# Expert tiles of an 8-expert layer in two parts, the first among the last stages of attention

## The chip, the cores and the metric

The kernel runs on one core of a Trainium2 chip. The metric is the device time of one execution in microseconds; the median of three runs stands for a kernel. TensorE does matmuls and transposes, VectorE, ScalarE and GpSimd the elementwise work, SyncE and also ScalarE and GpSimd issue DMAs. Each engine works through its own instructions in order and waits on semaphores.

## The reference

For 32 batches of 128 tokens with 128 features (float32):

```python
x = x + tanh(g_xattn[0]) * cross_attention(x, ctx)    # 16 heads of 64, 77 keys + 1 null key
x = x + tanh(g_ffn[0]) * conv_ffn(norm(x))            # quantized, depthwise conv, 512 wide
x = x + tanh(g_xattn[1]) * depool(norm(x), ctx)
h = norm(x)
gate = h @ Wg                                         # 8 experts, each token takes its 2 best
for k in (0, 1):
    e = expert[token, k]
    x += tanh(g_ffn[1]) * weight[token, k] * (relu(h @ W1[e] + b1[e]) @ W2[e] + b2[e])
```

W1 is 128 x 512 and W2 is 512 x 128 for each of 8 experts. There are 4096 tokens, so 8192 rows pass through an expert.

## The kernel before

**Attention and what follows it** is a software pipeline of slots. `program` calls `slot(g, k, q, b, s)` on every engine; batch b takes four slots, q = 0 to 3, and slot s = 4b + q. Batch b is in its attention in slots 4b to 4b + 3; its convolution, depool and gate follow in the slots of b + 2, b + 3 and b + 4. In slot (b + 4, q = 3) the two experts of each token of batch b are turned into row numbers (`row_of`), with `so_far` the running count of rows per expert, and in the first two slots of b + 5 GpSimd scatters the normalized tokens with their result row number to `xe_d` in memory, sorted by expert (line 566). Slots 128 to 143 (b = 32 to 35) only empty the pipeline.

**Between the stages.** After slot 143 TensorE sums the counts (`n_done`, line 838). VectorE makes from them the number of tiles of 128 rows per expert, rounded up, and for each tile its start row and its expert (`tile_at`, lines 1335 to 1354). SyncE and ScalarE write 128 pad rows behind each expert's rows (`pad_experts`, lines 304 to 308); SyncE waits for pads and scatters and loads tiles. The 4.5 MB of expert weights go to SBUF into `G`, which attention reads up to slot 127.

**The tiles.** There are TILES = 64 + 8 = 72. For tile i:
- SyncE loads xt, four buffers; `load_tile` (line 440) waits until tile i − 4 was transposed (`xT_out`) and its row ids copied (`out_id`).
- TensorE's `tile(i)` (line 849) does eight matmul instructions h(i) (line 855, 4 chunks), the transpose of tile i + 1 (line 847), and eight y(i − 2) (line 865).
- ScalarE copies the transposed rows (line 1006) and applies relu to h (line 1012).
- VectorE's `tile(i)` (line 1371) copies W1 of tile i + 1 (`take_weight`, line 1369; it first loads the expert's number into a register), W2 of tile i − 1 (line 1377), waits for y(i − 2) and adds b2 into ye (line 1383), and copies the row ids of tile i − 1 to row_out (line 1388).
- GpSimd's `put` (line 574) scatters ye to `ye_d` (line 579).

**The end.** When all ye have landed, ScalarE fetches the two results of each token, 512 KB for four batches, into two buffers in turn (lines 1028, 1032); VectorE multiplies and adds them (line 1406, eight instructions for four batches), and SyncE stores 256 KB to out (line 456).

Of the kernel before, what the change touches and what calls it, by code (L numbers as in the profile page):

```python
# [7 lines left out]
F32 = mybir.dt.float32  # L8
# [35 lines left out]
def build(nc, a, out):  # L44
# [18 lines left out]
    TILES = 2 * B * S // 128 + E  # L63
# [12 lines left out]
    with ctx:  # L76
# [132 lines left out]
        at_most = ffn[0:1, :, :].rearrange("p a n -> p (a n)")[:, 0:TILES * E].rearrange("p (t e) -> p t e", e=E)  # L209
        at_most_n = ffn[0:1, :, :].rearrange("p a n -> p (a n)")[:, TILES * E:2 * TILES * E].rearrange("p (t e) -> p t e", e=E)  # L210
        tile_f = ffn[0:1, :, :].rearrange("p a n -> p (a n)")[:, 2 * TILES * E:2 * TILES * E + 6 * TILES].rearrange("p (i t) -> p i t", i=6)
# [12 lines left out]
        with ExitStack() as first:  # L224
# [13 lines left out]
        yg = pads[:, :, :].rearrange("p t d -> p (t d)")[:, 0:4 * GB * D].rearrange("p (i b k d) -> p i b k d", i=2, b=GB, k=2)  # L238
# [6 lines left out]
        POS = T2[:, 128:128 + E]  # L245

# [36 lines left out]
            h_out w1_in w2_in hbT_in y_out ye_in ye_st0 ye_st1 ye_st2 ye_st3 pads_ready id_ready out_id got0 got1""".split()  # L283
# [19 lines left out]
        def pad_experts(eng, experts):  # L303

            eng.wait_ge(m["rows_known"], 1)
            for e in experts:
                at = eng.value_load(pad_row[0:1, e:e + 1], min_val=0, max_val=E * CAP - 128)
                eng.dma_start(xe_d[bass.ds(at, 128), :], pads[:, e, :]).then_inc(m["padded"], 16)
# [43 lines left out]
        def _(sp):  # L352
# [47 lines left out]
            def slot(g, k, q, b, s):  # L400
# [10 lines left out]
                if q == 0:  # L411
                    if 4 <= b + 9 < CT_LAST:
                        need(sp, m["cT_done"], b + 8)
                        sp.dma_start(rows[:, (k + 1) % 2, :], a["ctx_2048"][(b + 9) % B]).then_inc(ld_rows[(k + 1) % 2], 16)
                    if valid(b - 1):
                        need(sp, m["hp_ready"], b - 2)
                        sp.dma_start(patch[:, (k + 1) % 2, :], a["ctx_2048"][b - 1]).then_inc(ld_patch[(k + 1) % 2], 16)

# [4 lines left out]
            sp.wait_ge(m["s_done"], 4 * B)  # L423
            sp.dma_start(eW1[:, :, 0:FF], a["L1_ffn_W1"].rearrange("e p f -> p e f")).then_inc(ld["moe"], 16)
            sp.dma_start(eW2, a["L1_ffn_W2"].rearrange("e (c p) d -> p e c d", p=128)).then_inc(ld["moe"], 16)
            sp.dma_start(b2r, a["L1_ffn_b2"].partition_broadcast(128)).then_inc(ld["moe"], 16)
            for e in range(E):
                sp.dma_start(eW1[:, e, FF:FF + FFC], a["L1_ffn_b1"][e].rearrange("(c p) -> p c", p=128),
                             allow_slow_non_contiguous=True).then_inc(ld["moe"], 16)

# [3 lines left out]
            pad_experts(sp, range(0, E // 2))  # L434
            for i in range(2):
                sp.wait_ge(m[f"scattered{i}"], 16 * B)
# [17 lines left out]
            with sp.Fori(0, NG) as t:  # L454
                sp.wait_ge(m["moe_sum"], 2 * GB * (t + 1))
                sp.dma_start(out_v[t], x_res[:, bass.ds(GB * t, GB), :]).then_inc(m["stored"], 16)
# [3 lines left out]
        def _(pool):  # L460
# [26 lines left out]
            step(pool.memset(so_far[:, :], 0.0))  # L487
# [16 lines left out]

            def slot(g, k, q, b, s):
                if isinstance(b, int) and b == B + 1 and q == 0:
# [55 lines left out]
                if q < 2 and valid(b - 5):  # L562
                    apart(pool, m["id_ready"], b - 4)
# [3 lines left out]
                                            xs[:, o, q, :], None).then_inc(m[f"scattered{o}"], 16)  # L567

# [3 lines left out]


            def put(u, j):

                i = 4 * u + j
                apart(pool, m["ye_in"], i + 1)
                apart(pool, m["out_id"], i + 1)
                pool.indirect_dma_start(ye_d, bass.IndirectOffsetOnAxis(ap=row_out[:, j, :], axis=0), ye[:, j, :], None)\  # L579
                    .then_inc(m[f"ye_st{j}"], 16)  # L580

            for j in range(4):
                put(0, j)
            with pool.Fori(1, TILES // 4) as u:
                for j in range(4):
                    put(u, j)
            for j in range(4):
                pool.wait_ge(m[f"ye_st{j}"], 16 * (TILES // 4))
# [24 lines left out]
        def _(pe):  # L613
# [71 lines left out]

            def slot(g, k, q, b, s):
                if s == -12:
                    gain_jobs()
# [35 lines left out]
                if valid(s - 3, 4 * B):  # L724
# [26 lines left out]
                if q == 3:  # L751
# [6 lines left out]
                    if valid(b - 4):  # L758
# [3 lines left out]
                        pe.matmul(POS, ones_bf[:, :], so_far[:, :], start=False, stop=True).then_inc(m["pos_done"], 1)  # L762
# [72 lines left out]

            pe.wait_ge(m["so_far_ready"], B)
            pe.wait_ge(m["pos_taken"], B)
            pe.matmul(POS, ones_bf[:, :], so_far[:, :], start=True, stop=True).then_inc(m["n_done"], 1)
            pe.wait_ge(ld["moe"], 16 * (3 + E))
            pe.wait_ge(m["tiles_known"], 1)  # L840


            def transpose_rows(i, j):

                pe.wait_ge(m[f"xt_in{j % 4}"], 4 * (i - j % 4) + 16)
                need(pe, m["xT_in"], i - 1)
                pe.transpose(bank[j % 2][:, 0:128], xt[:, j % 4, 0:D], ident[:, :]).then_inc(m["xT_out"], 1)  # L847

            def tile(i, j, n=TILES):
                if valid(i, n):  # L850
                    pe.wait_ge(m["xT_in"], i + 1)
                    pe.wait_ge(m["w1_in"], i + 1)
                    need(pe, m["hbT_in"], i - 1)
                    for c in range(FFC):
                        mm = pe.matmul(bank[2 + j % 2][:, 128 * c:128 * c + 128], w1_now[:, j % 4, 128 * c:128 * c + 128],  # L855
                                       xtT[:, j % 2, :], start=True, stop=True)
                    mm.then_inc(m["h_out"], 1)
                if valid(i + 1, n):
                    transpose_rows(i + 1, j + 1)
                if valid(i - 2, n):  # L860
                    pe.wait_ge(m["hbT_in"], i - 1)
                    pe.wait_ge(m["w2_in"], i - 1)
                    need(pe, m["ye_in"], i - 3)
                    for c in range(FFC):
                        mm = pe.matmul(bank[6 + j % 2][:, 0:D], hbT[:, (j + 2) % 4, c, :], w2_now[:, j % 2, c, :], start=(c == 0), stop=(c == FFC - 1))  # L865
                    mm.then_inc(m["y_out"], 1)
            transpose_rows(0, 0)
            for j in range(4):
                tile(j, j)
            with pe.Fori(1, TILES // 4 - 1) as u:  # L870
# [7 lines left out]
        def _(act):  # L878
# [41 lines left out]

            def slot(g, k, q, b, s):
                late_jobs(s)
                if valid(s - 2, 4 * B):
# [20 lines left out]
                if valid(s - 3, 4 * B):  # L944
# [6 lines left out]
                        .then_inc(m["oT_ready"], 1)  # L951
                if valid(b + 1):
# [43 lines left out]
            act.wait_ge(m["c_moe"], 1)  # L996
            act.activation(gp[:, 1, :], gp[:, 0, :], ACT.Exp).then_inc(m["g_exp"], 1)
            act.wait_ge(m["pads_ready"], 2)
            pad_experts(act, range(E // 2, E))


            def tile(i, j, n=TILES):
                if valid(i, n):
                    act.wait_ge(m["xT_out"], i + 1)
                    need(act, m["h_out"], i - 1)
                    act.activation(xtT[:, j % 2, :], bank[j % 2][:, 0:128], ACT.Copy).then_inc(m["xT_in"], 1)
                if valid(i - 1, n):
                    act.wait_ge(m["h_out"], i)
                    act.wait_ge(m["w1_in"], i)
                    need(act, m["y_out"], i - 4)  # L1010
                    for c in range(FFC):
                        ins = act.activation(hbT[:, (j + 3) % 4, c, :], bank[2 + (j + 1) % 2][:, 128 * c:128 * c + 128], ACT.Relu,  # L1012
                                             bias=w1_now[:, (j + 3) % 4, FF + c:FF + c + 1])
                    ins.then_inc(m["hbT_in"], 1)

            for j in range(8):
                tile(j, j)
            with act.Fori(2, TILES // 4) as u:
                for j in range(4):
                    tile(4 * u + j, j)  # L1020
            tile(TILES, 0)


            for j in range(4):
                act.wait_ge(m[f"ye_st{j}"], 16 * (TILES // 4))
            y_v = ye_d[0:2 * B * S, :].rearrange("(t b p k) d -> t p b k d", b=GB, p=S, k=2)
            for i in range(2):
# [407 lines left out]
```

## Time and profile before

| | us |
|---|---|
| median of 3 runs (lowest, highest) | 926.92 (925.45, 929.4) |
| the profiled execution | 924.12 |
| its span, first to last instruction | 922.3 |
| TensorE matmuls busy | 805.7 (87%) |
| VectorE busy | 621.1 (67%) |
| ScalarE busy | 546.5 (59%) |
| GpSimd busy | 422.7 (46%) |

Times of the trace are counted from the start of the span. PE is TensorE, PEld its weight loads, DVE VectorE, ACT ScalarE, POOL GpSimd, SP SyncE; SPq and ACTq are DMAs issued by them. PEclk is the share of the full TensorE clock that was granted.

### The profile page before, as it was taken

Reading aid. Unit: us, or ns where it says so; the run is one execution under the profiler, and the core shown is the slowest. Engines: PE = TensorE matmul, PEld = TensorE weight load, DVE = VectorE, ACT = ScalarE, POOL = GpSimd, SP = SyncE. Lnnn points to the kernel's source line nnn. Section 1 sums busy time; section 2 is a strip of 40 time slices with the busy share of each in tenths; the row PEclk is TensorE's granted clock in tenths of the full one; section 3 lists DMA queues with packets and bytes.
Section 4 is the critical chain, followed back from the end, with each engine's and each line's share of the span. In section 5 each row is a group of like instructions: output and inputs, shape, how many; then the busy total and the mean of one; then the engine's idle time right before and its main releaser. Section 6 shows DMA issues by size and latency. Waiting matters only on the chain.

```text
span 922.3 us, 24078 instructions
## 1 busy us (share of the span) xinstructions
PE 805.7 (87%) x6244; PEld 687.5 (75%) x6244; DVE 621.1 (67%) x2437; ACT 546.5 (59%) x2177; POOL 422.7 (46%) x848
## 2 busy tenths in 40 slices
PE   6999999999999999999999999998753499999920
PEld 5888888888887888887888787767532489999920
DVE  3745777777777777877777777778764455555535
ACT  5486767676776676776666676656511266666610
POOL 3012455445556445556545555544553144444420
PEclk9899999999999999999999999989865699999965
DMA  6410000000000000000000000000440122222236
GB/s 189 125 42 9 8 15 17 17 15 14 14 17 21 17 14 14 15 17 21 15 14 11 11 14 14 11 14 11 144 107 12 49 61 63 63 61 62 63 108 186
DMA packets 44417, 39.11 MB, mean 42 GB/s; under 512 B 10706, under 2 KB 38220, under 8 KB 44236
## 3 DMA queue, kind: packets, MB, share of 16 engines
q1 hardware_dynamic: 34296, 23.91, 8.9%
q0 software_dynamic: 4352, 8.95, 2.9%
q10 hardware_dynamic: 5664, 5.02, 1.8%
q8 instruction: 45, 0.74, 0.3%
q14 instruction: 60, 0.48, 0.2%
HBM read 25.74 MB, written 12.12 MB: 41 GB/s over the span
## 4 chain that ended last, share of the span: by engine, by line
PE 76%; DVE 11%; issue 5%; DMA 4%; POOL 2%; ACT 2%; DVEq 1%; SPq 0%; POOLq 0%; ACTq 0%
PE bank L682 11%; PE bank L683 9%; PE bank L684 9%; PE bank L855 8%; PE bank L732 8%; PE bank L865 7%; PE bank L705 6%; PE bank L829 5%; PE bank L713 5%; DMA pads<-ye_d 2%; DVE z L1209 1%; DVE raw_x L1120 1%; PE bank L723 1%; PE bank L847 1%; PE bank L756 1%
## 5 line engine op out<-in xcount | busy, mean ns | idle before, releaser
L941 ACT ACTIVATE probs<-bank,neg_top 128x78 f32<-128x78 f32 x512 | 157.9, 321 | 5.5 <-DVE neg_top L1146 4.9
L502 POOL TENSOR_SCALAR var_x<-mv_x 128x1 f32<-128x1 f32 x96 | 33.1, 344 | 269.7 <-DVE mv_x L1125 268.8
L927 ACT ACTIVATE probsT<-bank 78x512 f32<-78x512 f32 x128 | 76.1, 594 | 125.2 <-PE bank L713 125.1
L579 POOL DMA_INDIRECT ye_d<-ye,row_out x72 | 70.3, 977 | 96.5 <-DVE row_out L1388 91.9
L941 ACT ACTIVATION_READ_ACCUMULATOR probs<-bank,neg_top 128x1 f32 x512 | 103.3, 202 | 0.0
L1146 DVE TENSOR_REDUCE neg_top<-bank 128x4 f32<-128x312 f32 x128 | 59.7, 466 | 57.4 <-PE bank L705 56.9
L705 PE MATMUL bank<-G,hT 128*128 128x312 f32 x256 | 93.1, 445 | 0.5 <-ACT G L970 0.5
L732 PE MATMUL bank<-probsT,V 78*64 78x128 f32 x1024 | 85.6, 289 | 1.5 <-ACT V L955 1.1
L855 PE MATMUL bank<-xtT,w_now 128*128 128x128 f32 x576 | 83.0, 288 | 3.7 <-issue 2.0
L682 PE MATMUL bank<-ctxT_hi,A_lo 128*128 128x308 f32 x256 | 83.7, 327 | 1.3 <-DVE ctxT_lo L1213 1.3
L1012 ACT ACTIVATE hbT<-bank,w_now 128x128 f32<-128x128 f32 x288 | 81.7, 373 | 0.5 <-PE bank L855 0.5
L682 PE MATMUL bank<-wv_hi,ctxv_lo 128*77 128x256 f32 x256 | 79.8, 312 | 0.2 <-ACT V L955 0.2
L855 PEld LDWEIGHTS bank<-xtT,w_now 128*128 128x128 f32 x576 | 71.3, 195 | 11.7 <-issue 6.8
L713 PEld LDWEIGHTS bank<-ident,probs 128*78 128x78 f32 x512 | 58.1, 118 | 28.7 <-DVE probs L1156 1.6
L684 PE MATMUL bank<-ctxT_hi,A_hi 128*128 128x308 f32 x256 | 78.8, 308 | 0.0
L683 PE MATMUL bank<-ctxT_lo,A_hi 128*128 128x308 f32 x256 | 78.7, 308 | 0.0
L713 PE MATMUL bank<-ident,probs 128*78 128x128 f32 x512 | 77.6, 274 | 0.1
L566 POOL DMA_INDIRECT xe_d<-xs,row_now x64 | 70.8, 1107 | 14.7 <-issue 12.0
L865 PE MATMUL bank<-w_now,hbT 128*128 128x128 f32 x576 | 76.1, 275 | 0.1
L1369 DVE COPY w_now<-G 128x516 f32 x72 | 32.4, 449 | 64.3 <-PE bank L855 62.0
L684 PE MATMUL bank<-wv_hi,ctxv_hi 128*77 128x256 f32 x256 | 72.2, 282 | 0.0
L732 PEld LDWEIGHTS bank<-probsT,V 78*64 78x64 f32 x1024 | 54.3, 138 | 23.7 <-issue 20.6
(230 smaller groups left out, 2217.3 us busy)
## 6 DMA issues: line engine op xcount, KB each, us to landing
xt<-xe_d SPq DMA_DIRECT2D x72, 64.5 KB, 1.8
pads<-ye_d ACTq DMA_DIRECT2D x8, 512.0 KB, 4.6
patch<-ctx SPq DMA_DIRECT2D x34, 77.0 KB
rows<-ctx SPq DMA_DIRECT2D x30, 77.0 KB
G<-L_ffn_W SPq DMA_DIRECT2D x1, 2048.0 KB, 8.5
out<-x_res SPq DMA_DIRECT2D x8, 256.0 KB, 3.9
ye_d<-ye,row_out POOLq DMA_INDIRECT x72
G<-L_xattn_Wkv SPq DMA_DIRECT2D x1, 1024.0 KB, 6.4
```

The lines of the kernel that those rows point to most:

```text
L566: pool.indirect_dma_start(xe_d, bass.IndirectOffsetOnAxis(ap=row_now[:, o, q:q + 1], axis=0), xs[:, o, q, :], None).then_inc(m[f"scattered ...
L682: pe.matmul(o, w_lo, x_hi, start=first, stop=False)
L683: pe.matmul(o, w_hi, x_lo, start=False, stop=False)
L684: return pe.matmul(o, w_hi, x_hi, start=False, stop=last)
L705: pe.matmul(SC[s % 2][:, 0:QH * JN], hT[:, k % 2, :], G[:, g % 2, k, QH * q:QH * q + QH, :].rearrange("p h j -> p (h j)"), start=True, sto ...
L713: mm = pe.transpose(PT[0:JN, 128 * i:128 * i + 128], probs[:, t % 3, i, :], ident[:, :])
L732: mm = pe.matmul(AT[half_of:half_of + DH, S * (i // 2):S * (i // 2) + S], V[:, kt % 2, QH * qt + i, :], probsT[:, t % 2, i, :], start=True ...
L855: mm = pe.matmul(bank[2 + j % 2][:, 128 * c:128 * c + 128], w1_now[:, j % 4, 128 * c:128 * c + 128], xtT[:, j % 2, :], start=True, stop=True)
L865: mm = pe.matmul(bank[6 + j % 2][:, 0:D], hbT[:, (j + 2) % 4, c, :], w2_now[:, j % 2, c, :], start=(c == 0), stop=(c == FFC - 1))
L927: act.activation(probsT[:, t % 2, :, :].rearrange("p h s -> p (h s)"), PT[0:JN, :], ACT.Copy)\
L941: ins = act.activation(probs[:, s % 3, i, :], SC[s % 2][:, JN * i:JN * i + JN], ACT.Exp, bias=neg_top[:, s % 2, i:i + 1], accum_out=den[:, ...
L1012: ins = act.activation(hbT[:, (j + 3) % 4, c, :], bank[2 + (j + 1) % 2][:, 128 * c:128 * c + 128], ACT.Relu, bias=w1_now[:, (j + 3) % 4, F ...
```

## The change

The experts are done in two parts. Part A holds batches 0 to 27 (FIRST = 28) in 64 tiles, part B batches 28 to 31 in 16 tiles, 80 in all; each part rounds up and pads its experts on its own.

- The count of part A is taken in slot 128, its tables are made at the end of slots 128 and 129 (`count_rows`, `find_tiles`), and slots 134 to 143 have two tiles each, 20 in all: `tile_of(s, 0)` at the start of an engine's slot and `tile_of(s, 1)` in its middle (TensorE, ScalarE) or at its end (VectorE). GpSimd's `put` comes twice at the end of its slot.
- The scatters of part B go behind part A's rows in the same areas (`first_b`), after part A's pads have landed.
- The order inside the tiles changes: TensorE transposes tile i + 2 instead of i + 1; VectorE's tile begins with ye of tile i − 3, before both weight copies, and ends with row_out of tile i − 1 as before. `load_tile` keeps its waits.
- All eight pads of a part are issued by SyncE, part B's after load 63 and before load 64. W1 and b1 are loaded from slot 112 on, W2 and b2 in slot 128.
- GpSimd clears the pads in slot 125 instead of 132.
- VectorE makes part B's tables between tiles 20 and 23.
- At tile 71 ScalarE issues the fetches of part A's seven result groups at once, into buffers that attention has left free; VectorE does one half group's adds (4 instructions) after each tile from 74 to 82. The last group is fetched after the last ye has landed.

```diff
+    FIRST = B - GB
+    TILES_A = 2 * FIRST * S // 128 + E
+    TILES_B = 2 * GB * S // 128 + E
+    TILE_SLOT = 4 * B + 6
+    TILES_IN_SLOTS = 20
...
             # SyncE
-            pad_experts(sp, range(0, E // 2))
+            pad_experts(sp, 0)
...
-            with sp.Fori(1, TILES // 4) as u:
+            with sp.Fori(1, TILES_A // 4) as u:
                 for j in range(4):
                     load_tile(u, j)
+            pad_experts(sp, 1)
+            for i in range(2):
+                sp.wait_ge(m[f"scattered{i}"], 16 * B)
+            sp.wait_ge(m["tiles_known"], 2)
+            sp.wait_ge(m["padded"], 16 * (2 * E + 1))
+            with sp.Fori(TILES_A // 4, TILES // 4) as u:
+                for j in range(4):
+                    load_tile(u, j)
...
             # TensorE
+            def tile_of(s, i):
+                if TILE_SLOT <= s:
+                    n = 2 * (s - TILE_SLOT) + i
+                    tile(n, n % 4)
...
-                if valid(i + 1, n):
-                    transpose_rows(i + 1, j + 1)
+                if valid(i + 2, n):
+                    transpose_rows(i + 2, j + 2)
...
             # ScalarE
+                if i == TILES_A + 7:
+                    for j in range(4):
+                        act.wait_ge(m[f"ye_st{j}"], 16 * (TILES_A // 4))
...
+                    for t in range(NG - 1):
+                        act.dma_start(yg[t], y_v[t]).then_inc(m[f"got{t}"], 16)
...
             # VectorE
             def tile(i, j, n=TILES):
+                if valid(i - 3, n):
+                    e = expert_before(dve, j, 3)
+                    dve.wait_ge(m["y_out"], i - 2)
+                    landed(i - 3 if isinstance(i, int) else j - 3, i, j)
+                    dve.tensor_tensor(ye[:, (j + 1) % 4, :], Y_BANK[(j + 1) % 2][:, 0:D], b2r[:, e, :], ALU.add).then_inc(m["ye_in"], 1)
                 if valid(i + 1, n):
                     take_weight(i + 1, j + 1)
                 if valid(i - 1, n):
                     e = expert_before(dve, j, 1)
                     need(dve, m["y_out"], i - 2)
                     dve.tensor_copy(w2_now[:, (j + 1) % 2, :, :], eW2[:, e, :, :]).then_inc(m["w2_in"], 1)
-                if valid(i - 2, n):
-                    e = expert_before(dve, j, 2)
-                    dve.wait_ge(m["y_out"], i - 1)
...
                     dve.wait_ge(m["xT_out"], i)
...
                     dve.tensor_copy(row_out[:, (j + 3) % 4, :], xt[:, (j + 3) % 4, D:DX]).then_inc(m["out_id"], 1)
...
+            for i in range(TILES_A + 4, TILES + 3):
+                tile(i, i % 4)
+                if i >= TILES_A + 10:
+                    add(added // 2, added % 2)
+                    added += 1
+            for n in range(added, 2 * NG):
+                add(n // 2, n % 2)
```

## Rows read from the trace of the kernel before

**Rows 1.** The page, 40 slices of the span, TensorE's busy tenths.

```profile
PE   6999999999999999999999999998753499999920
```

**Rows 2.** Stretches from slot 128 on; their length, busy time and instructions of engines.

```profile
core 0: us, PE busy (x) PEld busy (x) DVE busy (x) ACT busy (x) POOL busy (x), PEclk, DMA share, GB/s
662.10:685.60 23.50, 14.38 (x91) 10.52 (x89) 16.24 (x60) 6.31 (x14) 13.98 (x30) 0.74 0.61 189
685.60:714.60 29.00, 10.05 (x42) 7.26 (x42) 14.28 (x71) 3.13 (x8) 12.91 (x24) 0.56 0.09 28
714.60:726.80 12.20, 0.62 (x2) 0.28 (x2) 8.46 (x30) 0.51 (x2) 1.92 (x2) 0.50 0.24 66
726.80:740.50 13.70, 11.73 (x78) 10.64 (x78) 4.12 (x14) 6.54 (x25) 3.35 (x3) 0.83 0.15 40
740.50:877.50 137.00, 134.40 (x1105) 127.58 (x1105) 71.75 (x258) 85.02 (x325) 62.07 (x65) 1.00 0.21 62
877.50:882.70 5.20, 5.04 (x43) 4.68 (x41) 2.63 (x10) 2.45 (x9) 2.85 (x3) 1.00 0.12 38
886.70:922.30 35.60, 0.00 (x0) 0.00 (x0) 18.23 (x64) 0.00 (x0) 0.00 (x0) 0.50 0.58 177
```

**Rows 3.** SyncE's waits from 700 us on: total us, times, longest.

```profile
SPq L28 <- DVE row_out L1388: 57.5, 67, 4.9
```

**Rows 4.** The timeline of a tile near the end: start, duration, engine, line.

```profile
874.47 0.42 DVE L1377 COPY w_now<-G 128x512 f32 x1
...
874.81 0.29 DVE L1383 TENSOR_TENSOR ye<-bank,G 128x128 f32<-128x128 f32 x1
875.02 0.14 DVE L1388 CAST row_out<-xt 128x1 uint32<-128x1 f32 x1
875.37 0.34 SPq L445 DMA_DIRECT2D xt<-xe_d  x1
875.63 0.27 PE L847 MATMUL bank<-ident,xt 128*128 128x128 f32 x1
875.74 1.06 PE L865 MATMUL bank<-w_now,hbT 128*128 128x128 f32 x8
875.82 0.43 DVE L1369 COPY w_now<-G 128x516 f32 x1 [0.66 <-PE bank L855]
...
876.17 0.42 DVE L1377 COPY w_now<-G 128x512 f32 x1
...
876.95 0.29 DVE L1383 TENSOR_TENSOR ye<-bank,G 128x128 f32<-128x128 f32 x1 [0.36 <-PE bank L865]
...
877.52 0.27 PE L847 MATMUL bank<-ident,xt 128*128 128x128 f32 x1
```

**Rows 5.** The chain that ended last, at the first tiles: start, us, what.

```profile
720.33 2.88 DMA xe_d<-pads
...
724.01 1.89 DMA xt<-xe_d
...
726.04 0.46 PE bank L847
...
729.50 2.07 PE bank L855 x8
```

**Rows 6.** The timeline of the end.

```profile
886.73 0.97 ACTq L1028 DMA_DIRECT2D pads<-ye_d  x2
891.73 1.14 DVE L1406 SCALAR_TENSOR_TENSOR x_res<-pads,gp,x_res 128x128 f32 x4 [8.62 <-DMA pads<-ye_d]
893.03 1.14 DVE L1406 SCALAR_TENSOR_TENSOR x_res<-pads,gp,x_res 128x128 f32 x4 [0.15 <-DVE x_res L1406]
...
918.21 1.14 DVE L1406 SCALAR_TENSOR_TENSOR x_res<-pads,gp,x_res 128x128 f32 x4 [0.15 <-DVE x_res L1406]
```

**Rows 7.** The timeline of VectorE's tables, first and last step.

```profile
715.61 0.15 DVE L1335 COPY n_rows<-bank 1x8 f32<-1x8 f32 x1
...
720.78 0.19 DVE L1354 TENSOR_SCALAR tile_at<-ffn 1x72 int32<-1x72 f32 x1
```

**Rows 8.** The timeline of SyncE's pads, four issues in one row.

```profile
716.98 3.69 SPq L308 DMA_DIRECT2D xe_d<-pads  x4
```

More of the change, by code:

```diff
@@ L301, in apart, with pad_experts @@
             eng.wait_ge(sem, count)
[L303 to L307, printed above, removed]
+        def pad_experts(eng, part):
+            eng.wait_ge(m["rows_known"], part + 1)
+            for e in range(E):
+                at = eng.value_load(pad_row[0:1, part, e:e + 1], min_val=0, max_val=E * CAP - 128)
                 eng.dma_start(xe_d[bass.ds(at, 128), :], pads[:, e, :]).then_inc(m["padded"], 16)
@@ L567, in slot @@
                                             xs[:, o, q, :], None).then_inc(m[f"scattered{o}"], 16)
+                if TILE_SLOT + 2 <= s < 16 * (NG + 1):
+                    for i in range(2):
+                        put(2 * (s - TILE_SLOT) + i - 4, (2 * s + i) % 4)
             program(pool, slot)
@@ L571, in _ @@
                 slot(NG + 1, 0, q, GB * (NG + 1), 16 * (NG + 1) + q)
[L574 to L584, printed above, removed]
+            with pool.Fori(TILES_IN_SLOTS // 4 - 1, TILES // 4) as u:
                 for j in range(4):
-                    put(u, j)
-            for j in range(4):
-                pool.wait_ge(m[f"ye_st{j}"], 16 * (TILES // 4))
+                    put(4 * u + j, j)
         JOBS = 21
@@ L833, in _ @@
             program(pe, slot)
+            N = TILES_IN_SLOTS
+            tile(N, 0)
+            tile(N + 1, 1)
             pe.wait_ge(m["so_far_ready"], B)
             pe.wait_ge(m["pos_taken"], B)
[L838 to L857, printed above, removed]
-                if valid(i + 1, n):
-                    transpose_rows(i + 1, j + 1)
-                if valid(i - 2, n):
[L861 to L870, printed above, removed]
+            pe.matmul(POS, ones_bf[:, :], so_far[:, 1, :], start=True, stop=True).then_inc(m["n_done"], 1)
+            tile(N + 2, 2)
+            tile(N + 3, 3)
+            with pe.Fori(N // 4 + 1, TILES // 4 - 1) as u:
                 for j in range(4):
@@ L994, in _ @@
             program(act, slot)
-            act.wait_ge(m["c_moe"], 1)
+            N = TILES_IN_SLOTS
+            for j in range(4):
+                tile(N + j, j)
+            act.wait_ge(m["gap_ready"], 1)
             act.activation(gp[:, 1, :], gp[:, 0, :], ACT.Exp).then_inc(m["g_exp"], 1)
[L998 to L1014, printed above, removed]
@@ L1128, in norm_by, with row, count_rows @@
                 return dve.tensor_scalar(dst, src, mv[:, 0:1], root[:, 0:1], ALU.subtract, ALU.mult)
+            n = [0]
+            def row(ins):
+                n[0] += 1
+                ins.then_inc(m["c_moe"], 1)
+                dve.wait_ge(m["c_moe"], n[0])
+            def count_rows(part, src, first):
+                count, up, tiles, ends = (n_rows[:, part, i, :] for i in range(4))
+                dve.wait_ge(m["n_done"], part + 1)
+                row(dve.tensor_copy(count, src))
+                dve.tensor_tensor(pad_row[:, part, :], n_rows[0:1, part, 0, :], first[0:1, :], ALU.add).then_inc(m["rows_known"], 1)
+                row(dve.tensor_scalar(up, count, 1.0 / 128, 63.5 / 128, ALU.mult, ALU.add))
+                row(dve.tensor_scalar(tiles, up, MAGIC, None, ALU.add))
+                row(dve.tensor_scalar(tiles, tiles, -MAGIC, None, ALU.add))
+                row(dve.tensor_tensor_scan(ends, tiles, zero_row[:, 0:E], 0.0, ALU.add, ALU.add))
+                if part == 0:
+                    row(dve.scalar_tensor_tensor(first_b[:, :], tiles, 128.0, first_row[:, :], ALU.mult, ALU.add))
@@ L1321, in _ @@
             program(dve, slot)
-            n = [0]
-            def row(ins):
-                n[0] += 1
-                ins.then_inc(m["c_moe"], 1)
-                dve.wait_ge(m["c_moe"], n[0])
-            row(dve.tensor_tensor(gp[:, 0, :], best_all[:, :, 1], best_all[:, :, 0], ALU.subtract))
-            count, up, tiles, ends = (n_rows[:, i, :] for i in range(4))
-            dve.wait_ge(m["n_done"], 1)
-            row(dve.tensor_copy(count, POS[0:1, :]))
-            dve.tensor_tensor(pad_row[:, :], n_rows[0:1, 0, :], first_row[0:1, :], ALU.add).then_inc(m["rows_known"], 1)
@@ L1357, in _ @@
+            tile(N + 1, 1)
+            count_rows(1, POS, first_b)
+            tile(N + 2, 2)
+            find_tiles(1, TILES_A, TILES_B, table_b)
+            tile(N + 3, 3)
+            add_offsets()
+            dve.tensor_tensor(gp[:, 0, :], best_all[:, :, 1], best_all[:, :, 0], ALU.subtract).then_inc(m["gap_ready"], 1)
+            with dve.Fori(N // 4 + 1, TILES_A // 4 + 1) as u:
+                for j in range(4):
+                    tile(4 * u + j, j)
             dve.wait_ge(m["g_exp"], 1)
```

284 lines of the change are left out of this document (189 added, 95 removed).

## The prediction

> **What bounds the kernel now.** I read the page's 40 slices first: TensorE is full up to slice 28 (650 us), thin in the last stages of attention, full in the expert tiles and empty at the end [rows 1]. The table by stretches puts numbers on it [rows 2]. From 685.6 to 714.6 us, the stretch of slots 134 to 143, TensorE is busy 10.05 of 29.0 us at a mean granted clock of 0.56; then 12.2 us go in tables, padding and the first load; the tiles run from 726.8 to 882.7; and 35.6 us remain in which TensorE does nothing while results are fetched and added. So four parts add up: attention's drain is a chain of hand-offs, the gap is a chain through SyncE and DMA, the tiles are TensorE's (134.40 of 137.00 us busy, 1105 instructions at 17 a tile, so 65 tiles of 2.11 us), and the end is DMA and VectorE.
>
> One thing under that 2.11 us matters most. The wait list of SyncE has 67 waits on row_out, the last step of VectorE's tile [rows 3]: each load of xt waits until the row ids of the tile four before it have been copied. The rows of one tile [rows 4] show the whole loop: row_out starts 0.21 us after ye and ends at 875.16, the load is issued at 875.37, and TensorE transposes that tile, the last, at 877.52. From issue to a waiting transpose the first load took 2.03 us (724.01 to 726.04 [rows 5]). 875.37 + 2.03 is 877.40, so the load is on time by about 0.1 us. From the end of y to the end of y two tiles later the loop is 0.15 (ye starts) + 0.21 + 0.14 (row_out) + 0.21 (issue) + 2.03 + 0.11 + 1.06 (y, with its modelled end) = 3.91 us, against two tiles of TensorE, 4.22. TensorE sets the pace, with 0.3 us to spare in two tiles.
>
> **What the change removes.** (a) The 12.2 us gap goes for part A: tables and pads are made in slots 128 and 129, and the first load comes before slot 134. (b) The end: now four rounds of two fetches, each followed by its adds, all after the last tile. Seven of eight results are fetched from tile 71 on and added in part during part B. What is left after the last y: until ye has landed 886.73 − 882.7 = 4.0 us; one fetch of 512 KB, for which two took 5.0 from issue to the first add [rows 6]; half of that would be 2.5, and I take 4.0, since the part before the bytes move doesn't halve; two adds of four, 2 x 1.29 = 2.6 [rows 6]; the last store, from 919.35 to 922.3, 2.95. Sum 13.6 us instead of 39.6. The other five leftover adds (6.5 us) hide in the 8 us before the last fetch lands.
>
> **What it adds.** (c) Eight tiles more, 80 for 72, since each part pads its experts: 16.9 us at 2.11.
>
> (d) Tables inside attention. From the count's copy to the last cast, VectorE took 715.61 to 720.97 [rows 7]; scaled by 64/72 in the four wide steps that is about 5 us, put ahead of xqT_lo in the chain of slot 130. Below, VectorE idles some 1 us a slot there; above, all lands on the chain. I take 4.5, so slot 134 starts at 690 instead of 685.6. Padding and first loads need eight pads 1.12 us apart (9 us), 2.9 to land and 2.8 for tile 0 [rows 5, 8], 15 us from the end of slot 128; slots 128 to 133 last 23.5 us now [rows 2], so they are ready, with little to spare. The weight loads are split and earlier; they stay hidden behind the slots. GpSimd's clearing of the pads moves from slot 132 to slot 125, from one of its chains into another: taken as even, 2 us either way. GpSimd's stores of the first tiles stand behind its statistics in each slot; row_out waits for the store four tiles back, which the long slots of (f) cover.
>
> (e) **The pace of the tiles.** The new VectorE tile does ye first, then both weight copies, then row_out; it takes ye one tile later (i-3), and TensorE transposes two ahead instead of one. The distance is again two tiles: yend(i-2), VectorE tile i-1 with row_out(i-2), load i+2, transpose in TensorE tile i. But two weight copies now lie inside it. From the rows of one tile: row_out at 875.02 to w1 at 875.82 is 0.80 (the register load of the expert's number), 0.35 to w2, 0.34 from w2 to the next step where nothing holds it (874.47 to 874.81), 0.14 for row_out. So row_out ends 0.15 + 0.80 + 0.35 + 0.34 + 0.14 = 1.78 us after y, and the loop is 1.78 + 0.21 + 2.03 + 0.11 + 1.06 = 5.19 us for two tiles: **2.60 us a tile**, no longer TensorE's pace but the load's. Bounds: 2.45, if 0.3 us of the register load overlaps the wait for y, and 2.75, if the clock sinks to 0.8 while TensorE is busy only 81% of the time (1.17 us of the loop becomes 1.46). The Trainium skill (DMA: Bandwidth & Descriptors, Anatomy of one DMA) gives a fixed 2.0 us and the bytes over 436 GB/s, an estimate of 2.15 us for this load, where the trace has 2.03.
>
> (f) **Twenty tiles in ten slots.** Unseen before, so bounds. Below: the loop of (e) and the slots' own TensorE work at full clock, 20 x 2.6 + 10.05 x 0.55 (at full clock) = 57.5 us. Above: nothing overlaps, 29.0 + 52 = 81; with the low clock a little over. Between, by the orders of the queues: where attention's step comes late in TensorE's slot and VectorE waits for it (q = 1: w2, q = 3: L1 and positions), the slot is VectorE's tile a 1.8 + load 2.24 + transpose and y 1.17 + the step 0.5 + VectorE's own 1.0 + tile b 1.8 = 8.5 us; where nothing is late it is the loop's 5.2. The 19 us in which TensorE now waits in this stretch hide, in part, behind tiles. Slots 134 and 135 hold the convolution at low clock and the second quantization: some 12 each. Then 5.2, 8.5, 6, 8.5, 5.5, 5.2, 6, 8.5: 77 in all; I take 76.
>
> (g) **The seam between parts.** SyncE pads part B after it issued load 63. Eight issues 9.0 us, 2.9 us for landing, 0.8 to the next issue [rows 5, 8]: 12.7, where the next load would have come after 2.6. Two more loads then go at once, which gives 1 back: 9 us. Bounds 3 (buffers cover more than I think) and 12.
>
> (h) Fetches and adds beside tiles 71 to 82: the adds put 1.29 us on VectorE's 1.8, 3.1 us against 2.6 for six tiles (3 us); seven issues of about 0.5 us [rows 6] on ScalarE 1. The fetches (3.7 MB) share the engines with xt loads: between 0 and 8, put into the range. Together 4. The tables of part B (18 small steps like those of [rows 7], 4.4 us over four tiles) 0 to 2, counted at 0: the slack of 0.8 us a tile in (e) hides most of it.
>
> **Sum.** 690 + 76 + 59 x 2.60 (153.4) + 4.2 (last h, at about 878.5, 1.0 after the last transpose, to the last y at 882.7) + 9 + 4 + 13.6 = **950.2 us of span**, against 922.3. The profiled run of before was 924.12, 1.8 above its span, and the median 926.92 is 2.8 above that: about **954 us**, 3% slower.
>
> **Rivals.**
> A, the forecast: the load loop sets the pace. 0.60.
> B, the pace stays at 2.11: the landing is hidden because it is asked for as early as before in tiles. All but (e) stands: 59 x 0.49 = 29 us less, 921; with quick slots (62) 907 of span, 912 in the median. For it: the distance of two tiles is kept; against it: the 67 waits [rows 3] and the 0.1 us margin [rows 4]. It decides below a pace of 2.12 us with (f) at 76, or below 2.36 with (f) at 62. 0.24, of which 0.06 within 0.5%. The Trainium skill (DMA: Bandwidth & Descriptors, Rules for kernel authors) says to issue a DMA early, compute, and wait late, so that its fixed cost overlaps; by that rule the tile loads cost nothing and B's time follows.
> C, the clock: hand-offs keep TensorE idle, and it stays at its 1.2 GHz level in the slots or later. Eight matmuls took 2.07 us there [rows 5], so a tile is 4.4 us, 20 of them 88 and with the slots' work about 98: +22, 976. For it, 0.56 in the drain; against it, 0.83 and then 1.00 as soon as tiles came [rows 2]. 0.11.
> D, the early part is not ready: padding behind the weight loads on SyncE's queue holds slot 133, +5 to +10: 962. 0.05.
>
> The range goes from B's middle, 918, to above C, 980. A alone: 936 to 968. Faster by over 0.5% (about what a measurement of this kernel can tell) 0.18, within 0.06, slower 0.76.
>
> **What would show it.** In the changed trace: in the loop after slot 143, TensorE should wait for DMA xt once per tile, its busy share be near 0.8, 17 instructions per 2.6 us, and row_out start about 1.65 us after y's end. Slots 134 to 143 should last over 60 us. TensorE should stand still some 9 us once, 16 tiles before the end. After the last y 14 us should follow. The prediction is wrong if the tile period stays near 2.1 us with no wait on xt, or if the slots take under 60 us.

## The result: 5.5% slower, by the load loop first

The changed kernel takes 979.37 us (median of 4 runs, 975.44 to 980.69) against 928.16 for the kernel before (4 runs): ratio 1.055, interval 1.0522 to 1.0578. The profiled execution has a span of 976.2 us against 922.3. The forecast was 954 with a range of 918 to 980 and slower as the likeliest. The sign held, and so did the load loop as the largest cause; the size was 25 us short, 51 us more than before where 27 were forecast. 979 lies outside the 936 to 968 that the forecast itself (A) was given: it falls within the stated range only because that range reached up to rival C.

The slices of the page after, to lay beside [rows 1]: behind slice 24 TensorE never comes back to 9, where it had six such slices in its tiles; the last two are 6 and 3 instead of 2 and 0. The second row is the granted clock, 7 to 8 tenths through the slots with tiles and 9 or more in the loop, so it is not the clock that holds TensorE in the loop.

```profile
PE   6899999999999999999999998886666677775763
PEclk9999999999999999999999999877777899999887
```

The stretches of the changed kernel, cut where its parts begin (length, busy time and instructions of each engine, clock, DMA), to lay beside [rows 2]:

```profile
core 0: us, PE busy (x) PEld busy (x) DVE busy (x) ACT busy (x) POOL busy (x), PEclk, DMA share, GB/s
665.00:691.00 26.00, 13.83 (x82) 10.37 (x80) 19.04 (x78) 6.20 (x16) 12.54 (x26) 0.71 0.40 123
691.00:774.30 83.30, 54.40 (x367) 51.28 (x367) 34.55 (x147) 28.49 (x108) 30.53 (x39) 0.81 0.11 32
774.30:796.40 22.10, 16.28 (x103) 14.72 (x104) 10.87 (x45) 7.49 (x30) 8.19 (x9) 0.85 0.17 48
796.40:894.30 97.90, 75.44 (x605) 70.09 (x603) 39.80 (x144) 46.44 (x177) 39.24 (x36) 1.00 0.17 47
894.30:906.10 11.80, 2.28 (x17) 2.00 (x18) 1.12 (x4) 1.31 (x5) 1.16 (x2) 0.78 0.21 62
906.10:928.70 22.60, 18.93 (x136) 18.10 (x137) 8.99 (x33) 10.50 (x40) 7.58 (x7) 0.89 0.15 44
928.70:962.50 33.80, 24.63 (x178) 23.35 (x177) 18.21 (x70) 12.79 (x48) 10.87 (x11) 0.90 0.52 162
```

From 796.4 to 894.3 TensorE does 605 instructions, 35.6 tiles, in 97.9 us: **2.75 us a tile** where [rows 2] had 2.11, and it is busy 77% of it at a full clock. The wait lists say for what. SyncE (from 700 us on; total, times, longest) and TensorE (796 to 894 us):

```profile
SPq L28 <- DVE row_out L1274: 150.9, 65, 15.2
```

```profile
PE bank L718 <- DMA xt<-xe_d: 21.2, 17, 1.3
```

SyncE's waits on row_out, 57.5 us in [rows 3], are 150.9. TensorE waits for xt in every second tile only, 1.25 us at a time: the loop spans two tiles, so one wait pays for both. The timeline of such a pair, to lay beside [rows 4]:

```profile
806.26 0.33 PE L718 MATMUL bank<-ident,xt 128*128 128x128 f32 x1 [1.22 <-DMA xt<-xe_d]
806.45 1.15 PE L736 MATMUL bank<-w_now,hbT 128*128 128x128 f32 x8
...
807.77 0.29 DVE L1265 TENSOR_TENSOR ye<-bank,G 128x128 f32<-128x128 f32 x1 [1.87 <-PE bank L736]
808.33 0.27 PE L718 MATMUL bank<-ident,xt 128*128 128x128 f32 x1
...
808.79 0.43 DVE L1251 COPY w_now<-G 128x516 f32 x1 [0.73 <-PE bank L726]
...
809.13 0.42 DVE L1271 COPY w_now<-G 128x512 f32 x1
...
809.47 0.15 DVE L1274 CAST row_out<-xt 128x1 uint32<-128x1 f32 x1
...
811.64 0.33 PE L718 MATMUL bank<-ident,xt 128*128 128x128 f32 x1 [1.20 <-DMA xt<-xe_d]
```

SyncE's load between them:

```profile
809.86 0.34 SPq L467 DMA_DIRECT2D xt<-xe_d  x1
```

y ends at 807.60, ye starts at 807.77, the first weight copy 1.02 later, the second 0.34 later, row_out 0.34 later, and it ends at 809.62: 2.02 us after y. SyncE issues the load at 809.86, and the transpose that waited starts at 811.64, 1.78 later; y follows it by 0.19 and takes 1.15. The loop is 2.02 + 0.24 + 1.78 + 0.19 + 1.15 = 5.38 us for two tiles, 2.69, near the 2.75 of the stretch.

The end, to lay beside [rows 6], is the last y, the last store of ye, the last fetch and the last adds:

```profile
961.39 1.13 PE L736 MATMUL bank<-w_now,hbT 128*128 128x128 f32 x8 [0.52 <-DVE w_now L1271]
...
964.78 0.96 POOL L539 DMA_INDIRECT ye_d<-ye,row_out  x1 [0.30 <-issue]
967.11 0.37 ACTq L1097 DMA_DIRECT2D w_out<-ye_d  x1
...
971.13 2.31 DVE L1513 SCALAR_TENSOR_TENSOR x_res<-w_out,gp,x_res 128x128 f32<-128x128 f32 x8 [0.60 <-DMA w_out<-ye_d]
```

After the last y (962.5) 13.7 us follow. All terms side by side:

| term | forecast, us | measured, us |
|---|---|---|
| start of slot 134 | 690 | 691.0 |
| slots 134 to 143, to h(20) | 76 | 83.3 |
| h(20) to h(26), beside part B's tables | 6 x 2.60 = 15.6 | 22.1 |
| 35.6 tiles of the loop | 92.6 | 97.9 |
| seam between the parts, over one tile | 9 | 11.8 − 2.75 = 9.05 |
| that one tile | 2.60 | 2.75 |
| eight tiles behind it | 20.8 | 22.6 |
| the rest to the last y, with fetches and adds | 8.4 x 2.60 + 4.2 + 4 = 30.0 | 33.8 |
| behind the last y | 13.6 | 13.7 |
| span | 950.2 | 976.2 |

Of the 26.0 us by which the span was missed, about 8.9 are the pace (0.15 us in each of 59 tiles), 7.3 the slots, 5.6 the stretch with part B's tables and 2.5 the fetches and adds, both beyond the pace, and 1.0 the start of slot 134.

### The profile page after: what moved, and what is told of

The parts are those of the page before. It is cut to its first block, busy times and chain, and to the rows that moved or that the text cites. A ratio compares the mean times of both kernels' runs of the same rounds, so it can differ in the third digit from the quotient of the medians.

```text
span 976.2 us, 24401 instructions
## 1 busy us (share of the span) xinstructions
PE 838.6 (86%) x6381; PEld 719.2 (74%) x6381; DVE 629.0 (64%) x2488; ACT 556.8 (57%) x2217; POOL 439.8 (45%) x856
## 4 chain that ended last, share of the span: by engine, by line
PE 65%; DVE 12%; DMA 9%; issue 7%; DVEq 2%; ACT 2%; POOL 1%; SPq 1%; ACTq 1%; POOLq 0%
PE bank L710 10%; PE bank L711 8%; PE bank L712 8%; PE bank L803 7%; DMA xt<-xe_d 7%; PE bank L736 6%; PE bank L776 5%; PE bank L907 5%; PE bank L784 4%; PE bank L726 3%; PE bank L718 2%; DVE z L1365 1%; DVEq L333 1%; DVE raw_x L1185 1%; PE bank L794 1%
## 5 line engine op out<-in xcount | busy, mean ns | idle before, releaser
L539 POOL DMA_INDIRECT ye_d<-ye,row_out x80 | 85.9, 1073 | 138.6 <-DVE ye L1265 111.7
L726 PE MATMUL bank<-xtT,w_now 128*128 128x128 f32 x640 | 96.4, 299 | 17.8 <-issue 13.6
L726 PEld LDWEIGHTS bank<-xtT,w_now 128*128 128x128 f32 x640 | 86.9, 211 | 20.1 <-issue 19.4
L977 ACT ACTIVATE xtT<-bank 128x128 f32<-128x128 f32 x80 | 22.2, 278 | 136.3 <-PE bank L718 130.4
L1302 DVE TENSOR_REDUCE neg_top<-bank 128x4 f32<-128x312 f32 x128 | 59.7, 466 | 58.1 <-PE bank L776 57.6
L736 PE MATMUL bank<-w_now,hbT 128*128 128x128 f32 x640 | 95.0, 296 | 0.6 <-DVE w_now L1271 0.5
L987 ACT ACTIVATE hbT<-bank,w_now 128x128 f32<-128x128 f32 x320 | 91.2, 377 | 1.3 <-PE bank L726 1.3
L736 PEld LDWEIGHTS bank<-w_now,hbT 128*128 128x128 f32 x640 | 85.7, 208 | 2.1 <-issue 0.9
L718 PE MATMUL bank<-ident,xt 128*128 128x128 f32 x80 | 26.3, 332 | 62.4 <-DMA xt<-xe_d 61.1
L605 POOL DMA_INDIRECT xe_d<-xs,row_now x64 | 70.5, 1101 | 18.0 <-issue 11.8
```

The costliest lines, as they stand in the source:

```text
L726: mm = pe.matmul(H_BANK[j % 2][:, 128 * c:128 * c + 128], w1_now[:, j % 4, 128 * c:128 * c + 128], xtT[:, j % 2, :], start=True, stop=True)
L736: mm = pe.matmul(Y_BANK[j % 2][:, 0:D], hbT[:, (j + 2) % 4, c, :], w2_now[:, j % 2, c, :], start=(c == 0), stop=(c == FFC - 1))
L987: ins = act.activation(hbT[:, (j + 3) % 4, c, :], H_BANK[(j + 1) % 2][:, 128 * c:128 * c + 128], ACT.Relu, bias=w1_now[:, (j + 3) % 4, FF ...
```

## The experiments

All are compared with the kernel before on the same chip. First four that test the load loop and the slots.

### row_first: row_out ahead of the weight copies

```diff
             # VectorE, tile(i), behind ye
+                if valid(i - 1, n):
+                    dve.wait_ge(m["xT_out"], i)
+                    landed(i - 1 if isinstance(i, int) else j - 1, i, j)
+                    dve.tensor_copy(row_out[:, (j + 3) % 4, :], xt[:, (j + 3) % 4, D:DX]).then_inc(m["out_id"], 1)
                 if valid(i + 1, n):
                     take_weight(i + 1, j + 1)
...
-                    dve.wait_ge(m["xT_out"], i)
-                    landed(i - 1 if isinstance(i, int) else j - 1, i, j)
-                    dve.tensor_copy(row_out[:, (j + 3) % 4, :], xt[:, (j + 3) % 4, D:DX]).then_inc(m["out_id"], 1)
```

> The changed kernel with one step of VectorE's tile moved: row_out directly behind ye, ahead of both weight copies. Load-loop theory: row_out ends 0.27 + 0.21 + 0.15 = 0.63 us after y instead of 2.02, the loop of two tiles is 5.45 - 1.39 = 4.06 us, under TensorE's 4.22, so the waits for DMA xt in the loop vanish, the tile period falls from 2.74 to about 2.15 us and some 52 tiles give back 0.6 us each, a little more in the slots: 942 to 950 us. Rival (VectorE's total work, the clock or the traffic of the two parts set the pace): the period stays at 2.7 and the time within 5 us of 979.

Measured: 933.69 us (7 runs), ratio 1.008 (1.0052 to 1.0109). Some 44 us (1.055 to 1.008) come back from moving one instruction of 0.14 us by two places. In its trace a stretch of the loop and one tile of it:

```profile
786.50:858.40 71.90, 69.79 (x581) 66.34 (x580) 37.62 (x136) 44.49 (x170) 34.18 (x34) 1.00 0.22 63
```

```profile
827.23 1.13 PE L726 MATMUL bank<-xtT,w_now 128*128 128x128 f32 x8
827.38 0.29 DVE L1265 TENSOR_TENSOR ye<-bank,G 128x128 f32<-128x128 f32 x1
827.59 0.14 DVE L1269 CAST row_out<-xt 128x1 uint32<-128x1 f32 x1
828.20 0.27 PE L718 MATMUL bank<-ident,xt 128*128 128x128 f32 x1
```

581 instructions are 34.2 tiles, 2.10 us each: TensorE's own pace, with no wait for xt. row_out ends 0.5 us after y. The theory stands; the time came out 8 us below the 942 to 950 expected, since the slots up to h(20) also fell, from 83.3 to 72.7 us: their tiles waited on the same order.

### before_row_first: the same in the kernel before

```diff
             def tile(i, j, n=TILES):
+                if valid(i - 1, n):
+                    dve.wait_ge(m["xT_out"], i)
...
+                    dve.tensor_copy(row_out[:, (j + 3) % 4, :], xt[:, (j + 3) % 4, D:DX]).then_inc(m["out_id"], 1)
                 if valid(i + 1, n):
                     take_weight(i + 1, j + 1)
...
-                if valid(i - 1, n):
-                    dve.wait_ge(m["xT_out"], i)
...
-                    dve.tensor_copy(row_out[:, (j + 3) % 4, :], xt[:, (j + 3) % 4, D:DX]).then_inc(m["out_id"], 1)
```

> The kernel before with row_out at the head of VectorE's tile. Load-loop theory: the load had 0.1 to 0.3 us to spare in two tiles, so an earlier row_out buys nothing, TensorE sets 2.11 us: within 0.5% of 928. Rival (loads already hold the old loop): 5 to 10 us faster.

Measured: 927.61 us (10 runs), ratio 1.0004 (0.9982 to 1.0027): no change. The last load in its trace and the last transpose, which is of the rows that it brings:

```profile
877.08 0.34 SPq L445 DMA_DIRECT2D xt<-xe_d  x1
```

```profile
881.08 0.27 PE L847 MATMUL bank<-ident,xt 128*128 128x128 f32 x1
```

Here 4.00 us lie between them; in [rows 4], 875.37 and 877.52, it was 2.15. At the end of the old tile i and at the head of the new tile i + 1 VectorE reaches row_out at nearly the same moment, but it is now the row_out of the next tile, so each load is released about a tile earlier. The loads got almost 2 us more and the time did not change: the old pace of 2.11 was not held by them.

### before_new_tile: the new order alone, in the kernel before

```diff
             # TensorE
-                if valid(i + 1, n):
-                    transpose_rows(i + 1, j + 1)
+                if valid(i + 2, n):
+                    transpose_rows(i + 2, j + 2)
...
             # VectorE, tile(i)
+                if valid(i - 3, n):
+                    dve.wait_ge(m["y_out"], i - 2)
...
                     take_weight(i + 1, j + 1)
...
                     dve.tensor_copy(w2_now[:, (j + 1) % 2, :, :], eW2[:, e, :, :]).then_inc(m["w2_in"], 1)
-                if valid(i - 2, n):
-                    dve.wait_ge(m["y_out"], i - 1)
```

> The kernel before, one part, no tiles in the slots, with only the new order inside the tiles (transposes two ahead, ye of i-3 first, row_out last, ScalarE's order too). Load-loop theory: the period becomes 2.74 us in 70 tiles, 0.63 x 70 = 44 us: about 972. Rival (the slow pace belongs to the split, its traffic or a lower clock): under 935.

Measured: 968.32 us (4 runs), ratio 1.0455 (1.0398 to 1.0511). A stretch of its tiles and its wait (from 680 us on):

```profile
742.50:907.30 164.80, 131.33 (x1028) 119.01 (x1029) 66.93 (x240) 79.11 (x303) 64.93 (x60) 1.00 0.17 47
```

```profile
PE bank L847 <- DMA xt<-xe_d: 50.8, 61, 11.8
```

1028 / 17 = 60.5 tiles in 164.8 us, 2.72 each. One part, no tiles in the slots, no second traffic, the clock at its 2.4 GHz level in this stretch: the slow pace needs nothing but the order inside the tile.

### four_in_slots: four tiles in the slots instead of twenty

```diff
-    TILE_SLOT = 4 * B + 6
+    TILE_SLOT = 4 * B + 14
-    TILES_IN_SLOTS = 20
+    TILES_IN_SLOTS = 4
```

> The changed kernel with 4 tiles in slots 142 and 143 instead of 20 in 134 to 143. In the changed kernel 20 tiles and the ten slots took 83 us. If tiles in slots hide nothing (each stall is only moved), ten slots take about 29 + 4 x 2.75 = 40 us and 16 more tiles in the loop 16 x 2.75 = 44, 84 in all: 979, same. If they overlap as I forecast (the sum of both parts less about 5 to 8 us), 984 to 988. If interleaving costs more than it hides (stalls that cool the clock), under 972.

Measured: 978.86 us (4 runs), ratio 1.058 (1.0532 to 1.0629), the same as the changed kernel. The position matmul of slot 143 in its trace:

```profile
726.09 0.17 PE L840 MATMUL bank<-so_far,ones_bf 128*128 128x8 bf16 x1
```

The same in the changed kernel:

```profile
771.63 0.17 PE L840 MATMUL bank<-so_far,ones_bf 128*128 128x8 bf16 x1
```

Slot 134 begins at 690.8, so the ten slots last 35.3 us with four tiles; in the changed kernel, from 691.0, 80.6 us. Sixteen more tiles cost 45.3 us there, 2.83 each, against 2.75 in the loop. The tiles between the stages hid nothing, where the prediction let a part of TensorE's 19 us of waiting hide behind them: sixteen tiles that fill TensorE's idle time should have cost less than in the loop.

### puts_first, ve_pair_first: what stands in the slots

In row_first TensorE stood still 6.6 us at slot 140. The timeline of that stop:

```profile
735.31 0.18 DVE L1190 BATCH_NORM_AGGREGATE mv_x<-raw_x 128x2 f32<-128x6 f32 x1
735.66 0.24 POOL L532 TENSOR_SCALAR var_x<-mv_x 128x1 f32<-128x1 f32 x1 [7.62 <-DVE mv_x L1190]
...
738.15 0.96 POOL L539 DMA_INDIRECT ye_d<-ye,row_out  x1 [0.30 <-issue]
739.21 0.15 DVE L1269 CAST row_out<-xt 128x1 uint32<-128x1 f32 x1 [2.96 <-DMA ye_d<-ye,row_out]
...
740.13 0.47 DVE L1251 COPY w_now<-G 128x516 f32 x1 [0.76 <-issue]
...
740.70 2.05 PE L726 MATMUL bank<-xtT,w_now 128*128 128x128 f32 x8 [6.61 <-issue]
```

Read backwards: TensorE's h waits for the weights copied at 740.13; VectorE comes to them behind row_out, which waits for a store of ye; that store stood behind GpSimd's statistics, and these behind VectorE's own moments at 735.31, which belong to attention. The eight matmuls then take 2.05 us where the loop has 1.06 to 1.15: the clock has fallen to its lower level (1.2 GHz). The stop of 4.6 us at slot 136 ends in the same 2.05 us; after the shorter stops of this run, 2.6 and 1.6 us, eight matmuls took 1.13. Two edits on top of row_first, the second containing the first:

```diff
             # GpSimd, slot: moved from its end to its start (puts_first)
+                if TILE_SLOT + 2 <= s < 16 * (NG + 1):
+                    for i in range(2):
+                        put(2 * (s - TILE_SLOT) + i - 4, (2 * s + i) % 4)
...
             # VectorE, slot: moved from its end to its start (ve_pair_first)
                 tile_of(s, 0)
+                tile_of(s, 1)
...
-                tile_of(s, 1)
```

> On top of row_first: GpSimd's two stores of ye stand at the start of its slot instead of behind its statistics and scatters. In row_first row_out of slot 140 waited 2.96 us for a store that had stood behind GpSimd's statistics, and TensorE stood still 6.6 us there. If that queue order is a cause of the stalls in the slots, this one shrinks to under 4 us, and the stretch of 74 us falls to about 68: 925 to 930 us. Rival (the stalls come from VectorE's second tile standing behind its attention steps alone): within 2 us of 933.7.

Measured: 934.83 us (8 runs), ratio 1.0077 (1.0049 to 1.0105), the same as row_first. The stop at slot 140 fell from 6.6 to 3.5 us, but the ten slots only from 70.0 to 68.9. My expectation of 925 to 930 fell: the order of GpSimd's queue lengthened one stop and did not cause it.

> On top of puts_first: VectorE does both tiles of a slot at the slot's start instead of the second at its end. If TensorE's stalls of 4.6 us (slot 136) and 6.6 us (slot 140) come from the weights of its next tile standing behind VectorE's attention steps, they go, the clock stays up, and the ten slots come to 60 to 64 us: 918 to 924. Rival: attention's steps, now behind both tiles, arrive later by as much, no change or up to 5 us more than puts_first.

Measured: 924.03 us (8 runs), ratio 0.9939 (0.9911 to 0.9967), 11 us less. TensorE's waits from 690 to 800 us:

```profile
PE bank L726 <- issue: 8.7, 7, 3.3
PE bank L726 <- DVE w_now L1251: 5.8, 3, 3.8
PE bank L726 <- ACT xtT L977: 2.3, 1, 2.3
```

The first row was 19.6 us with a longest of 6.6 in row_first and 15.3 with a longest of 4.6 in puts_first. The position matmul of slot 143 stands at 751.21, the ten slots last 59.7 us, where puts_first had 68.9. So a large part of the stops was TensorE's next tile waiting for weights that stood behind VectorE's attention steps, and what attention's own steps lost by standing behind both tiles was less than that.

### pads_spread, fetch_spread: the seam and the fetches

On top of ve_pair_first, and the second on top of the first:

```diff
             # SyncE (pads_spread)
-            with sp.Fori(1, TILES_A // 4) as u:
+            with sp.Fori(1, 8) as u:
                 for j in range(4):
                     load_tile(u, j)
-            pad_experts(sp, 1)
+            sp.wait_ge(m["rows_known"], 2)
+            for e in range(E):
+                load_tile(8 + e // 4, e % 4)
+                at = sp.value_load(pad_row[0:1, 1, e:e + 1], min_val=0, max_val=E * CAP - 128)
+                sp.dma_start(xe_d[bass.ds(at, 128), :], pads[:, e, :]).then_inc(m["padded"], 16)
+            with sp.Fori(10, TILES_A // 4) as u:
+                for j in range(4):
+                    load_tile(u, j)
...
             # ScalarE (fetch_spread)
-                    for t in range(NG - 1):
-                        act.dma_start(yg[t], y_v[t]).then_inc(m[f"got{t}"], 16)
+                if TILES_A + 7 <= i < TILES_A + 7 + NG - 1:
+                    t = i - TILES_A - 7
+                    act.dma_start(yg[t], y_v[t]).then_inc(m[f"got{t}"], 16)
```

> On top of ve_pair_first: part B's eight pads go one by one behind the loads of tiles 32 to 39 instead of together after load 63. The stop of 9.1 us at the seam goes: 8 to 9 us less than ve_pair_first. Rival (eight pads hold SyncE's loads wherever they stand): 1.1 us a pad against 2.1 us a tile, at most 3 us of the gain lost.

In the changed kernel the seam is this, SyncE's issues, to lay beside [rows 8]:

```profile
893.78 8.09 SPq L328 DMA_DIRECT2D xe_d<-pads  x8
904.26 1.69 SPq L467 DMA_DIRECT2D xt<-xe_d  x2
```

Measured: 914.34 us (4 runs), ratio 0.9839 (0.9803 to 0.9875), 9.7 us less. The stop is gone whole: a pad between two loads fits into SyncE's spare time.

> On top of pads_spread: ScalarE issues the seven fetches one per tile (71 to 77) instead of all at tile 71. If the two stops near tiles 73 and 75 (about 5 us together in row_first) come from ScalarE's queue and from tile loads standing behind 3.7 MB, 3 to 5 us less than pads_spread. Rival (the bytes collide whenever they move): within 1 us.

Measured: 913.41 us (4 runs), ratio 0.9837 (0.9799 to 0.9874). The two ratios can't be told apart: the medians differ by 0.9 us, which is what the rival said. The single profiled spans (914.4 and 910.6 us) differ by more, but the first is of the slowest run of pads_spread; whether spreading helps stays open. TensorE's waits for xt from 820 us on are 3.7 and 4.1 us, so the loads are not what it would help.

### spread_four: does the interleaving pay once it is mended?

The kernel fetch_spread with the edit of four_in_slots.

> The kernel fetch_spread with only 4 tiles in slots 142 and 143. There, twenty tiles and the slots took 60 us; with four it was 35 us in the run with four tiles of the unmended kernel. Sixteen tiles in the loop at 2.11 us are 34: 69 against 60, so 922 us if the slots now hide part of the tiles. Rival (the tiles in the slots bring nothing, the other edits did all): 913.

Measured: 920.21 us (6 runs), ratio 0.9926 (0.9898 to 0.9954); fetch_spread stands at 0.9837, and the intervals don't touch. So with VectorE's order mended, 16 tiles in the slots now save about 7 to 8 us, where they saved nothing before. In the traces the ten slots last 58.8 us with twenty tiles (fetch_spread) and 35.8 with four (this run): 1.44 us a tile, against 2.11 in the loop.

### before_eight_fetches: the end without the parts

```diff
             # ScalarE, kernel before
-            for i in range(2):
-                act.dma_start(yg[:, i, :, :, :], y_v[i]).then_inc(m[f"got{i}"], 16)
-            with act.Fori(1, NG // 2) as u:
-                for i in range(2):
-                    act.wait_ge(m["moe_sum"], 2 * GB * (2 * u + i - 1))
...
+            for t in range(NG):
+                act.dma_start(yg[t], y_v[t]).then_inc(m[f"got{t}"], 16)
```

> The kernel before, one part, with all eight fetches issued at once behind the last ye, into the buffers that the change uses, instead of two at a time each behind the adds. At the 210 to 223 GB/s of two fetches 4.2 MB take 19 to 20 us, then the last adds 2.6 and the store 2.95: 25.5 us behind the last ye instead of 35.6, 917 us. It tells how much of the change's gain at the end needs no parts. Rival (fetch and store together are bound by bytes already): above 924.

Measured: 916.99 us (6 runs), ratio 0.9878 (0.9852 to 0.9904). Its end:

```profile
890.27 0.96 ACTq L1043 DMA_DIRECT2D wv_lo<-ye_d  x2
...
894.30 4.66 DVE L1416 SCALAR_TENSOR_TENSOR x_res<-wv_lo,gp,x_res 128x128 f32<-128x128 f32 x16 [7.75 <-DMA wv_lo<-ye_d]
...
899.00 4.67 DVE L1416 SCALAR_TENSOR_TENSOR x_res<-attnT,gp,x_res 128x128 f32<-128x128 f32 x16
903.70 4.67 DVE L1416 SCALAR_TENSOR_TENSOR x_res<-ffn,gp,x_res 128x128 f32<-128x128 f32 x16
```

From the first fetch to the end of the span (916.0) 25.7 us pass instead of 35.6, as expected, though for another reason: the adds now run back to back, 2.33 us a group, so VectorE bounds this end and not the bytes. One small edit gives 11 us of the 15 that the change gives with all its mendings (0.9878 against 0.9837, whose intervals overlap).

## Why the prediction came out as it did

**(e), the pace: the mechanism shown, the size 0.15 us low.** row_first and before_new_tile show from both sides that row_out behind the weight copies makes the load the bound. The wait for xt comes in every second tile, 1.25 us long, and not in each as I wrote. The mis-sized term is the step from y to the end of row_out: 1.78 forecast, 2.02 measured. Of the 0.24, 0.22 lies between ye and the first weight copy, 1.02 from start to start. I took 0.80 for it, which [rows 4] have between row_out and that copy; but ye lasts 0.29 us and row_out 0.14, which is 0.15 of the 0.22, and the idle time before the copy is 0.73 for 0.66. The load itself was a little shorter than taken, 1.78 to 1.84 us for 2.03. The estimate of 2.15 in the prediction goes by the Trainium skill (DMA: Bandwidth & Descriptors, Anatomy of one DMA), whose fit is for DMAs issued by GpSimd; this load is issued by SyncE, and the trace has less. The loop so summed is 2.69 us a tile; what makes up the last 0.06 to 2.75 is not shown.

**B, the rival by the rule of issuing early and waiting late,** fell: the wait stayed two tiles behind the issue, but the issue itself had been put 1.5 us later. The Trainium skill (DMA: Bandwidth & Descriptors, Rules for kernel authors) says to issue early and wait late; here the issue was no longer early, since its release had moved, and the 61 waits for xt in before_new_tile show it.

**(f), the slots: 76 forecast, 83.3 measured; the overlap failed.** I let a part of TensorE's 19 us of waiting hide behind tiles, and put 81, with no overlap at all, above. four_in_slots shows that nothing was hidden: 16 tiles cost 45.3 us there, 2.83 each. Two causes were found. The loads behind row_out took 10.6 us of these slots (83.3 to 72.7 in row_first), and VectorE's second tile behind its attention steps took 9.2 (68.9 to 59.7 in ve_pair_first). Both stood in my sum as reasons for long slots, so what failed is what I let overlap beside them. I also wrote that long slots cover row_out's wait for the store four tiles back. It took 2.96 us at slot 140 of row_first, and puts_first shows that it was not what set the time. What I did not count is that long stops bring the clock down: the changed kernel has 0.81 over this stretch, and eight matmuls take 2.04 instead of 1.06 us after its stop of 4.6 us, 1.69 and 1.39 after those of 2.5 and 3.3. Rival C came true in part. How the 7.3 us divide between overlap and clock is not shown.

**(h), part B's tables, counted at 0: 22.1 us measured for six tiles, 6.5 over the forecast and 5.6 over six at 2.75.** Of the 5.6, 2.2 fall before the first table step: the first two tiles, which start at a low clock after a stop of 2.5 us, take 7.7 us (774.27 to 782.00). The four tiles beside the tables take 14.4 instead of 11.0, so 3.4 us came of some 4.3 us of table steps. The reason given was 0.8 us of slack on VectorE per tile, and VectorE does idle 32.5 of the 97.9 us of the loop, waiting for y. That did not help, because the tables stand in its queue ahead of steps that others wait for. In the changed kernel it is row_out (TensorE waits for xt 1.44, 1.01 and 1.41 us); in row_first, where row_out stands ahead, it is the weights:

```profile
777.79 1.15 PE L726 MATMUL bank<-xtT,w_now 128*128 128x128 f32 x8 [1.96 <-DVE w_now L1251]
...
781.38 1.13 PE L726 MATMUL bank<-xtT,w_now 128*128 128x128 f32 x8 [1.44 <-DVE w_now L1251]
```

There the same four tiles take 13.0 us (770.52 to 783.47) instead of 8.4 at 2.10, 4.6 us more. No run takes the tables away.

**(h), fetches and adds: 4 forecast, 6.5 measured** (33.8 less 8.4 tiles at 2.75 and 4.2; 7.8 at the forecast pace). I had put 0 to 8 into the range for the fetches. Two waits for xt in it are 3.89 and 3.58 us long, where the loop has 1.25. The loads that end them take 4.57 and 5.28 us from issue to transpose (930.12 to 934.69, 938.68 to 943.96), beside the fetches' 3.7 MB, where the loop has 1.78.

**(a), (b), (d), (g) held:** the gap is gone, 13.7 us at the end for 13.6, slot 134 at 691.0 for 690, the seam 9.05 for 9, and pads_spread confirms the seam.

## What to carry to other kernels

When the order of steps inside a pipelined tile is changed, don't count the distance between load and use in tiles: write down the whole loop, from the release of a buffer over the issue, the landing and the use back to the release, and compare it with that many tiles of the bounding engine. A small copy that releases a buffer belongs near the head of its engine's tile, ahead of the large copies (here 0.14 us of copy moved 44 us), and extra work placed in the queue ahead of steps that others wait for can cost nearly its full length, even where the engine idles elsewhere (some 4.3 us of tables cost 3.4 and 4.6 us here). Before splitting work to shorten an end, try the cheap edit of that end: here issuing all fetches at once brought 11 us without any of the split's costs.

## What the runs showed of the hardware

Of seven fetches issued in a row on ScalarE's queue the later ones took much more than 0.5 us each. In the changed kernel:

```profile
929.48 0.39 ACTq L1094 DMA_DIRECT2D wv_lo<-ye_d  x1
...
930.45 1.41 ACTq L1094 DMA_DIRECT2D attnT<-ye_d  x2
...
931.89 1.89 ACTq L1094 DMA_DIRECT2D ffn<-ye_d  x2
933.81 2.38 ACTq L1094 DMA_DIRECT2D ctxT_hi<-ye_d  x1
```

The first takes 0.39 us, the last 2.38, all seven 6.7; from 930.36 to 936.29, 5.93 us, ScalarE computes nothing. So in this kernel the price of an issue grew once several of 512 KB stood behind each other; why is not shown.
